# Attention output of a transformer layer in four pieces: three in the drain of the attention, one in the block of the norms

## The diff under test

Pieces of 256 tokens take the place of halves of 512. The first three pieces are interleaved by a table with the eleven drain steps. Bias and result are taken by VectorE straight from PSUM; `bo` times the gate is added to the whole of x ahead of it. The rounding of weights goes from ScalarE to VectorE, and it and the work of GpSimd go into the block of the attention. The last piece stands between the first steps of the first norm. For this the tiles of the feed-forward are placed by hand in the arena of the attention.

```diff
@@ -187,6 +187,7 @@
         m.a, m.l, m.r = a, l, r
         with nc.sbuf_tensor("ffn_tile", [P, FFN_W], F32) as m.ffn, nc.sbuf_tensor("raw", [P, NG * QB, P], F32) as m.raw:
+            m.arena_offset = nc._sbuf_addr_for_side(None)
             with nc.sbuf_tensor("attention_arena", [P, 34976], F32) as m.arena:
                 load_and_constants(m)
                 hC = m.arena[:, 0:N]
@@ -194,8 +195,10 @@
                 mod = Modulation(m)
                 layer_norm(m, LayerNorm(m, m.xC, hC, m.scale1(0, 1, 0), m.shift(0, 0, 0), tmp=2 * N, mod=mod),
                            meanwhile=lambda pool: attention_constants(m, pool), loaded=m.x_loaded)
-                decayed_attention(m, hC, mod)
-            feed_forward(m, mod)
+                feed_forward_tiles(m)
+                output = AttentionOutput(m, m.f.qkv)
+                decayed_attention(m, hC, mod, output)
+                feed_forward(m, mod, output)
...
-        statistics(0)
-        statistics(1)
+        for s in range(2):
+            statistics(s)
+            if between:
+                between[s]()
...
             gating_constants(m, pool)
+            pool.wait_ge(z.filled, lines_tile(NCH - 1) + 1)
+            output.on_gpsimd(pool)
...
                 if 0 <= k - LAG - BEHIND:
                     values(k - LAG - BEHIND)
+                if k == UNITS:
+                    pe.wait_ge(z.weighted, UNITS)
+                if k >= UNITS:
+                    output.on_tensor(pe, k - UNITS, z.raw_saved)
...
-            put_lines(NCH - 1)
             dve.wait_ge(z.constants, MODULATED)
             mod.rest_on_vector(dve)
             dve.wait_ge(z.constants, GATES)
             gates = m.rowg[:, 0:2 * E]
             m.dve.on(dve)(nc.vector.tensor_scalar(gates, gates, 1.0, None, ALU.add))
             nc.vector.reciprocal(gates, gates)
+            output.on_vector(dve, lambda: put_lines(NCH - 1))
...
-def attention_output(m, mod, tmp, norms):
...
+class AttentionOutput:
+    PIECES = T // (2 * P)
+    TURN_AT = {0: (0, 1), 1: (2,), 2: (3,), 4: (4,), 5: (5,)}
+    BACK_AT = {1: (0,), 2: (1,), 3: (2,), 4: (3,), 6: (4,), 7: (5,)}
+    SUM_AT = {3: 0, 5: 1, 8: 2}
+    def __init__(self, m, tmp):
+        self.m = m
+        self.z = semaphores(m.sem, "ao_", ("turned", "normed", "turned_back", "biased", "wo_summed", "x_added", "w_high"))
+        self.rec = tmp[:, 0:2 * NH].rearrange("p (u h) -> p u h", u=2)
+        self.on = tmp[:, 64:64 + 4 * D].rearrange("p (u c) -> p u c", u=4)
+        self.oC = tmp[:, 1024:1024 + N]
+        self.gated_bias = m.small[:, 106:107]
+    def raw_bank(self, k):
+        bank = self.m.bank[2 if k >= QB - 2 else 0]
+        return bank[:, (k % 2) * SUP:(k % 2 + 1) * SUP]
+    def back_bank(self, c):
+        return self.m.bank[3 if c == self.PIECES - 1 else 1][:, 0:2 * P]
+    def sum_bank(self, c):
+        return self.m.bank[3 if c == self.PIECES - 1 else 1][:, SUP:SUP + 2 * P]
+    def cut(self, c):
+        return slice(c * 2 * P, (c + 1) * 2 * P)
+    def turn(self, pe, k, saved):
+        m, z = self.m, self.z
+        pe.wait_ge(saved, (NG - 1) * self.PIECES + k // 2 + 1)
+        after(pe, z.normed, k - 1)
+        for hg in range(NG):
+            mm = m.nc.tensor.transpose(self.raw_bank(k)[:, hg * P:(hg + 1) * P], m.raw[:, hg * QB + k, :], m.ident[:, :])
+        mm.then_inc(z.turned, 1)
+    def back(self, pe, k):
+        m, z = self.m, self.z
+        pe.wait_ge(z.normed, k + 1)
+        if k % 2 == 0:
+            after(pe, z.biased, k // 2)
+        m.nc.tensor.transpose(self.back_bank(k // 2)[:, (k % 2) * P:(k % 2 + 1) * P], self.on[:, k % 4, :],
+                              m.ident[:, :]).then_inc(z.turned_back, 1)
+    def product(self, pe, c):
+        m, z = self.m, self.z
+        pe.wait_ge(z.biased, c + 1)
+        after(pe, z.x_added, c)
+        m.nc.tensor.matmul(self.sum_bank(c), m.a("wo"), self.oC[:, self.cut(c)], start=True, stop=True).then_inc(z.wo_summed, 1)
+    def on_tensor(self, pe, step, saved):
+        for k in self.TURN_AT.get(step, ()):
+            self.turn(pe, k, saved)
+        for k in self.BACK_AT.get(step, ()):
+            self.back(pe, k)
+        if step in self.SUM_AT:
+            self.product(pe, self.SUM_AT[step])
+    def normalise(self, dve, k):
+        m, z = self.m, self.z
+        raw = self.raw_bank(k).rearrange("p (h c) -> p h c", c=32)
+        dve.wait_ge(z.turned, k + 1)
+        m.dve.on(dve)(m.nc.vector.reciprocal(self.rec[:, k % 2, :], raw[:, :, HD]))
+        after(dve, z.turned_back, k - 3)
+        m.nc.vector.tensor_tensor(self.on[:, k % 4, :].rearrange("p (h c) -> p h c", c=HD), raw[:, :, 0:HD],
+                                  self.rec[:, k % 2, :].unsqueeze(2).broadcast_to([P, NH, HD]), ALU.mult).then_inc(z.normed, 1)
+    def bias(self, dve, c):
+        m, z = self.m, self.z
+        dve.wait_ge(z.turned_back, 2 * c + 2)
+        m.nc.vector.tensor_scalar(self.oC[:, self.cut(c)], self.back_bank(c), m.a("bv"), None, ALU.add).then_inc(z.biased, 1)
+    def add(self, dve, c):
+        m, z = self.m, self.z
+        x = m.xC[:, self.cut(c)]
+        dve.wait_ge(z.wo_summed, c + 1)
+        m.nc.vector.scalar_tensor_tensor(out=x, in0=self.sum_bank(c), scalar=m.gated(0, 2, 0), in1=x, op0=ALU.mult,
+                                         op1=ALU.add).then_inc(z.x_added, 1)
+    def on_vector(self, dve, put_lines):
+        m, nc, z = self.m, self.m.nc, self.z
+        step = m.dve.on(dve)
+        def high(name):
+            nc.vector.tensor_copy(m.ffn_high[name][:, :], ffn_columns(m, name)).then_inc(z.w_high, 1)
+        step(nc.vector.tensor_tensor(self.gated_bias, m.gated(0, 2, 0), m.a("bo"), ALU.mult))
+        step(nc.vector.tensor_scalar(m.xC[:, :], m.xC[:, :], self.gated_bias, None, ALU.add))
+        for k in range(3):
+            self.normalise(dve, k)
+        put_lines()
+        self.normalise(dve, 3)
+        self.bias(dve, 0)
+        dve.wait_ge(m.ffn_loaded, 16)
+        high(FIRST_SPLIT[0])
+        self.add(dve, 0)
+        self.normalise(dve, 4)
+        self.bias(dve, 1)
+        self.normalise(dve, 5)
+        high(FIRST_SPLIT[1])
+        self.add(dve, 1)
+        high(FIRST_SPLIT[2])
+        self.bias(dve, 2)
+        self.add(dve, 2)
+    def on_gpsimd(self, pool):
+        m, nc, z = self.m, self.m.nc, self.z
+        nc.gpsimd.memset(m.rwT_full.bitcast(F32)[:, :], 0.0)
+        expert_rows(m, pool)
+        for i, name in enumerate(FIRST_SPLIT):
+            pool.wait_ge(z.w_high, i + 1)
+            nc.gpsimd.tensor_tensor(m.ffn_low[name][:, :], ffn_columns(m, name), m.ffn_high[name][:, :], ALU.subtract)
+    def finish(self, mod, norms):
+        m, nc, z = self.m, self.m.nc, self.z
+        last = self.PIECES - 1
+        saved = 2 * last
+        with nc.Block() as block:
+            @block.tensor
+            def _(pe):
+                def ready(pe, s):
+                    if s == 1:
+                        self.back(pe, saved)
+                        self.back(pe, saved + 1)
+                    if s == 2:
+                        self.product(pe, last)
+                    if s == 3:
+                        pe.wait_ge(z.x_added, last + 1)
+                for k in (saved, saved + 1):
+                    for hg in range(NG):
+                        mm = nc.tensor.transpose(self.raw_bank(k)[:, hg * P:(hg + 1) * P], m.raw[:, hg * QB + k, :],
+                                                 m.ident[:, :])
+                    mm.then_inc(z.turned, 1)
+                norms[0].on_tensor(pe, ready)
+                norms[1].on_tensor(pe, norms[0].wait_put)
+            @block.vector
+            def _(dve):
+                for k in (saved, saved + 1):
+                    self.normalise(dve, k)
+                norms[0].on_vector(dve, between=(lambda: self.bias(dve, last), lambda: self.add(dve, last)))
+                norms[1].on_vector(dve)
+                mod.sims_on_vector(dve)
+            @block.scalar
+            def _(act):
+                mod.roots_on_scalar(act)
+                for norm in norms:
+                    norm.on_scalar(act)
...
+def feed_forward_tiles(m):
+    f, at = Shared(), 0
+    def take(name, width, dt=F32):
+        nonlocal at
+        at += width
+        assert at <= m.arena.shape[1]
+        return m.nc.alloc_sbuf_tensor_at(name, [P, width], dt, offset=m.arena_offset + 4 * (at - width))
     m.ffn_high, m.ffn_low = {}, {}
-    def take_parts(stack, names):
+    def take_parts(names):
         for name in names:
-            m.ffn_high[name] = tile(stack, name + "_high", E * D, F32R)
-            m.ffn_low[name] = tile(stack, name + "_low", E * D, F32R)
+            m.ffn_high[name], m.ffn_low[name] = take(name + "_high", E * D, F32R), take(name + "_low", E * D, F32R)
+    f.h, f.rwT_full, f.sel_r = take("ffn_h", N), take("rounded_rwT", N, F32R), take("rounded_sel_e", E * P, F32R)
+    start = at
+    f.n1 = take("ffn_n1", N)
+    take_parts(FIRST_SPLIT)
```

(57 more changed lines are left out.)

## What the kernel has to compute

```python
scores = jnp.einsum('bqhd,bkhd->bhqk', q, k) * scale
scores = scores * jnp.exp(-alpha * jnp.abs(idx[:, None] - idx[None, :]))
attn = jax.nn.softmax(scores, axis=-1)                  # 16 heads of 8 channels, 1024 tokens
out = jnp.einsum('bhqk,bkhd->bqhd', attn, v).reshape(B, T, D)
x = x + ga * (out @ Wo.T + bo)                          # the attention output
h = _layernorm(x, axis=-1) * (1 + cb) + sb              # first norm of the next block
n1 = _layernorm(h, ln1_w, ln1_b)                        # second norm
# ... then gating, and q, k, v of n1 by the weights of 8 experts
```

## Where the time went without the edit

| | |
|---|---|
| median of 3 runs | 551.93 us (551.48 to 570.59) |
| the profiled execution's own time | 555.25 us |
| span of its slowest core | 553.3 us |
| PE busy | 483.2 us (87%) |
| DVE busy | 419.6 us (76%) |
| ACT busy | 374.7 us (68%) |
| POOL busy | 233.2 us (42%) |
| ACT L1201, exponentials, x256 | 138.6 us, 592 ns each |
| DVE L1181, decay and maxima, x128 | 150.2 us, 1221 ns each |

### Profiler output for the unedited kernel

One profiled execution on the slowest core, in us unless ns is written; L12 is line 12 of the kernel. 1 busy time (PEld: TensorE's weight loads), 2 busy tenths in 40 slices (PEclk: granted clock), 3 DMA queues, 4 the chain that ended last, 5 costly groups with the idle time before them and its releaser, 6 DMA issues. The chain is left out here.

```text
span 553.3 us, 10518 instructions; the slowest of 8 cores (543.7 to 553.3 us)
## 1 busy us (share of the span) xinstructions
PE 483.2 (87%) x3655; PEld 311.3 (56%) x3655; DVE 419.6 (76%) x907; ACT 374.7 (68%) x693; POOL 233.2 (42%) x355
## 2 busy tenths in 40 slices
PE   3918999999999999767899899899788888887897
PEld 2703344434444444455788575676646777776786
DVE  4699998899999985287787629677799799984432
ACT  4762888888888889755532656685376789965532
POOL 4268687667766674440000000025003788843200
PEclk9855999999999999989999999999999799999887
DMA  5056734644410003000000000000530000000000
GB/s 149 23 156 197 237 114 121 211 121 123 123 42 2 1 3 115 1 0 2 0 1 0 2 1 1 1 1 1 219 132 0 2 0 2 2 1 0 1 0 9
DMA packets 9732, 29.29 MB, mean 53 GB/s; under 512 B 2512, under 2 KB 3536, under 8 KB 9296
## 3 DMA queue, kind: packets, MB, share of 16 engines
q1 hardware_dynamic: 7948, 26.20, 15.6%
q10 hardware_dynamic: 1348, 1.90, 1.1%
q0 software_dynamic: 384, 0.53, 0.4%
HBM read 23.38 MB, written 5.24 MB: 52 GB/s over the span
## 5 line engine op out<-in xcount | busy, mean ns | idle before, releaser
L1181 DVE CUSTOM_DVE_ANT_0 attention_arena<-bank,attention_arena 128x1024 f32<-128x1024 f32 x128 | 150.2, 1221 | 12.7 <-PE bank L1039 10.6
L1201 ACT ACTIVATE attention_arena<-bank 128x512 f32<-128x512 f32 x256 | 138.6, 592 | 21.9 <-PE bank L1052 15.8
L970 POOL TENSOR_TENSOR attention_arena<-attention_arena 128x256 f32<-128x256 f32 x128 | 76.5, 613 | 41.5 <-DVE attention_arena L1181 40.0
L1113 PE MATMUL bank<-attention_arena 128*32 128x256 f32 x1024 | 81.6, 391 | 0.7 <-ACT attention_arena L1201 0.2
L115 PE MATMUL bank<-ident 128*128 128x128 f32 x520 | 68.6, 284 | 0.1
L2018 POOL TENSOR_TENSOR scaled_low<-ffn_tile,scaled_high 128x512 fp32r<-128x512 f32 x8 | 10.3, 1293 | 135.9 <-ACT scaled_high L2082 135.9
L115 PEld LDWEIGHTS bank<-ident 128*128 128x128 f32 x520 | 65.3, 200 | 3.1 <-issue 2.1
L2536 POOL TENSOR_TENSOR mixer_arena<-mixer_arena 128x1536 f32<-128x1536 f32 x15 | 51.6, 3449 | 6.8 <-ACT mixer_arena L2464 6.8
L1113 PEld LDWEIGHTS bank<-attention_arena 128*32 128x32 f32 x1024 | 20.3, 108 | 38.4 <-ACT attention_arena L1201 28.1
L1088 PE MATMUL bank<-attention_arena 51*128 51x256 bf16 x384 | 37.7, 274 | 1.7 <-ACT attention_arena L1201 1.1
L1039 PE MATMUL bank<-attention_arena 64*128 64x512 bf16 x128 | 27.1, 421 | 13.2 <-DMA attention_arena<-k_parts 8.7
(11 more groups left out here) (407 smaller groups left out, 1009.9 us busy)
## 6 DMA issues: line engine op xcount, KB each, us to landing
late<-exp_w SPq DMA_DIRECT2D x1, 4694.5 KB, 15.6
ffn_tile<-ffn_w SPq DMA_DIRECT2D x2, 1536.0 KB, 8.3
attention_arena<-q_parts SPq DMA_DIRECT2D x16, 96.0 KB
ffn_tile<-q_parts SPq DMA_DIRECT2D x16, 96.0 KB
attention_arena<-before_folded SPq DMA_DIRECT2D x8, 144.0 KB
attention_arena<-q_folded SPq DMA_DIRECT2D x7, 144.0 KB
attention_arena<-after_folded SPq DMA_DIRECT2D x7, 144.0 KB
att_tile<-att_w SPq DMA_DIRECT2D x1, 908.0 KB, 7.5
```

What stands on the lines that cost most here:

```text
L970: nc.gpsimd.tensor_tensor(own(k), own(k), t.rowmax[:, k % 32:k % 32 + 1].broadcast_to([P, 2 * P]), ALU.subtract).then_inc(z.lowered, 1)
L1113: mm = nc.tensor.matmul(pv[32 * h:32 * (h + 1), :], t.vstat[g % 2][:, j, h, :], t.probsT[:, b % PROBS, h // 2, h % 2, :], start=(s == 0), ...
L1181: nc.vector.tensor_tensor_reduce(weighted(k), score[k % 2][:, :], t.decay[:, start:start + T], 1.0, NEG, ALU.mult, ALU.max, t.rowmax[:, k ...
L1201: nc.scalar.activation(t.probsT[:, b % PROBS, e].rearrange("p q t -> p (q t)"), tiles[tile_of(b, e) % 3], ACT.Exp).then_inc(z.emptied, 1)
```

## Measured

New time over old: 0.9928, so faster.

The changed kernel takes 547.75 us (median of 4 runs) against 551.7 us before: ratio 0.9928, 95% interval 0.9908 to 0.9947, so 4.0 us or 0.7% faster. In some executions a die runs at a lower clock; the comparisons leave those out. The profiled execution took 547.78 us, its slowest core (core 4) 546.0 us.

What follows compares the result with a forecast made beforehand. ScalarE's exponentials were taken to bound the last attention steps, then a chain of short links through three engines the output's block. 10.5 us gained less 4 lost gave 6.5, of which 6 were taken: 546.0 us, range 541.5 to 551.0.

Steps and rivals of the forecast that it cites:

- The block of the norms gets 10.5 us shorter: Output's block before the first norm's statistics: three quarters of the chain, rounding and GpSimd's work move out, gaining 10.5 us.
- The 3.0 us: Left ahead of the statistics: 2.0 us for turning two blocks and two normalisations, 1.0 for bias, product and add.
- TensorE ends the drain about 3.1 us later: Drain of the decayed attention: 4.8 us of added transposes and products less 1.7 us idle share, about 3.1 us later.
- GpSimd's 13.05 us start at 218.19 at the earliest and end near 231.3, as late as TensorE: Drain: GpSimd's work starts at the lines and ends near 231.3; the block can't close before it and TensorE finish.
- The drain closes 4 us later than before: End of the attention's block: TensorE's and GpSimd's added work, with TensorE's in-order waits on VectorE, closes it 4 us later.
- TensorE stops in most drain steps while it waits for VectorE: Eleven drain steps: TensorE, in order behind VectorE's answers, stops about a microsecond in most while ScalarE starves.
- the way to 554 us: Drain: TensorE's stops plus GpSimd's subtractions and VectorE's copies slowing each other close it 12.5 us later, against 10.5 gained.

Runs made afterwards that it cites:

- early copies: The changed kernel with VectorE's three weight-rounding copies moved ahead of GpSimd's first subtraction: 0.9861 of the time before (0.9771 to 0.9951).

## Looking back

### Why the prediction came out as it did

The forecast was 546.0 us with 541.5 to 551.0 as the range; measured were 547.75 us, 4.0 us less than before where about 6 were forecast. The direction held, and so did the main trade, a shorter block against a longer drain. The cost of the drain was sized too small, and the way in which it ends was wrong.

The main cause of the gain is that three of the four pieces of the attention output run in the drain of the decayed attention, where VectorE was idle (0 us busy in the 5 us from 221 to 226 us). With the three pieces put back into the norms' block, and the rounding, GpSimd's work and the gated bias left in the drain, the kernel took 1.0127 times the time before (interval 1.0081 to 1.0173): without them the change loses. The pieces took 10.4 us there and cost 4.4 us in the drain. The rest of the change, smaller pieces and the rounding out of the block, shortened the block by 0.9 us in that kernel on the core that was read; TensorE's clock was at 0.63 in its first 6 us, so this share is a rough one.

- *The block of the norms gets 10.5 us shorter*, from the 13.5 us between its opening and the first norm's statistics, of which 3.0 us remain: measured 11.3 us (29.2 to 17.9 from the opening to the squares). The 3.0 us, an estimate, came to 2.2 by the same count (13.5 - 11.3).
- *TensorE ends the drain about 3.1 us later*, 4.8 us of new work less 1.7 us of idle time. Where nothing of GpSimd's delayed it, with the subtractions replaced by fills or with all of GpSimd's work in the norms' block, the block opened 18.8 us behind the last score against 14.4 before: 4.4 us later. The work was undersized. Counted from start to start in the timeline of the changed kernel, the six turns of four transposes took 2.9 us (0.46 to 0.50 each) where 2.6 were taken, the six transposes back 1.2 us (0.10 to 0.26) where 0.7 were, the three products of 256 columns 1.7 us (0.53, 0.53 and 0.63) where 1.5 were: 5.8 us and not 4.8, of which 1.4 us and not 1.7 were absorbed. In the changed kernel itself TensorE ended 6.2 us later than before (19.9 against 13.7 us behind the last score), because it also waited 1.74 us for a bias behind a slowed copy.
- *GpSimd's 13.05 us start at 218.19 at the earliest and end near 231.3, as late as TensorE*: this step failed. GpSimd started at 219.80, because TensorE turned the lines at 219.29, behind new transposes, and not at 217.75. It took 14.2 us, mostly because its last two subtractions waited 0.64 and 0.63 us for their copies; it ended at 234.03, 2.7 us later than forecast. VectorE's copies and GpSimd's subtractions don't overlap: copies of 128x1024 that take 0.68 us by themselves took 1.40 and 2.67 us, each ending about 0.55 us behind the subtraction beside it. The Trainium skill, page "SBUF — State Buffer", section "Who interferes with whom", says that a VectorE copy in a two-port mode and a GpSimd instruction exclude each other for a whole instruction, the later one waiting. The trace agrees: the copies' ends follow the subtractions' ends (231.60 behind 231.05, 228.62 behind 228.06). The prediction named this slowing only as its way to a slower kernel, and put nothing in the sum for it.
- *The drain closes 4 us later than before*: measured 7.1 us (21.5 against 14.4), 4.4 of it the pieces' work on TensorE and 2.7 GpSimd's work and what it delays. Two ends lie close together. On six cores GpSimd's end sets the opening: with the last bias moved ahead of the last copy TensorE was done 1.8 us earlier, and the block opened at the same 21.5 us. On two cores, the slowest among them, TensorE's clock fell behind its wait of 1.73 us, and TensorE's end set the opening, at 22.0 us. Both ends are late for the same reason, the copies and the subtractions taking turns.
- The sum was 10.5 - 4 = 6.5 us, of which 6 were taken, and is 11.3 - 7.1 = 4.2 us on the core that was read (3.7 on the slowest), and 4.0 us in the time. A gain of the block that was 0.8 us larger than forecast, and the half microsecond taken off, hid part of a drain missed by 3.1 us; that is luck.
- *TensorE stops in most drain steps while it waits for VectorE*, the way to 554 us: that didn't come. In the drain of the changed kernel it waits once for any length, 1.74 us. The other half of that way, copies and subtractions slowing each other, did come, and is the 2.7 us.

The place of GpSimd's work was thus a loss inside a gain. With it in the norms' block and the pieces in the drain the stretch from the last score to the squares took 37.4 us against 39.4, with the same computation. The timed ratio, 0.9867 (0.9807 to 0.9928) against 0.9928 (0.9908 to 0.9947) for the changed kernel, fits that, though the intervals overlap.

### What to carry to other kernels

Moving a chain of short links into a stretch where one of its engines is idle pays what the chain took, less what it adds to the engine that is nearly full there: count that engine's work from start to start of neighbouring instructions, and take off no more than its idle share (of 1.7 us expected, 1.4 were used). Before another engine's work goes into the same stretch, see when it will end, since a block closes with its last engine; GpSimd's subtractions belong where neither the closing nor a VectorE copy waits for them: moving them and the rest of GpSimd's work out of the drain took 2.0 us off this stretch. When TensorE is freed early and nothing opens earlier, it only idles longer, and its clock may fall behind the gap: here 3.4 us of idle time instead of 1.6 made the next block 20.1 us long instead of 17.9.

### What the runs showed of the hardware

- A block that GpSimd finishes last opened 1.3 us behind the end of its last subtraction (1.31, 1.31, 1.30 and 1.31 us in the changed kernel and those with early copies, with the pieces in the block and with the bias first), and one that ScalarE finishes last 0.27 us behind it (before, with the fills, and with GpSimd's work in the block). So GpSimd as the last engine cost 1.0 us beyond its work, by the profile's times.
- A fill on GpSimd, which reads nothing, delayed a VectorE copy too: 1.24 and 1.47 us against 0.68, ending 0.54 and 0.55 us behind the fill. A select did as well: a copy that began at 222.65, while a select ran to 222.88, took 0.78 us and ended at 223.43, again 0.55 us behind. It goes the other way too: selects took 1.09 us each, and 1.35 to 1.47 us where a copy had begun first.
- A VectorE step on 128x2 elements with both operands in SBUF took 0.87 us instead of 0.16 beside a subtraction.
- TensorE's clock at the start of the norms' block (its mean over the first 7 us) stayed at 1.00 behind 0.76 us of idle time, on all 24 cores of three kernels. Behind 1.63 us it stayed at 1.00 on five cores and was 0.61 on one; behind 2.01 us it was 0.76 on six and 1.00 on two; behind 3.42 us 0.50 on seven and 0.78 on one; behind 5.5 to 5.8 us, with the pieces in the block, 0.50 to 0.77. In the drain of the changed kernel a wait of 1.73 us was followed by the lower level on two cores of eight. So idle time of 1.6 to 2.0 us was followed by either level, and cores of one execution differed.
